# A new order for the work around a 16-head cross-attention loop

### What is the reference?

```python
x = x + L0_xattn(ln(x), ctx)   # 1
x = x + L0_attn(ln(x))         # 2
x = x + L0_ffn(ln(x))          # 3
x = x + L1_xattn(ln(x), ctx)   # 4: 16 heads of 8, relative position bias
x = x + L1_attn(ln(x))         # 5: 8 heads of 128, causal
x = x + L1_ffn(ln(x))          # 6: routed experts

# 4
q = (h @ Wq).reshape(B, S, H, D); k, v = split(ctx @ Wkv)
scores = einsum('bhsd,bhkd->bhsk', q, k) + rel_bias[buckets]
out = einsum('bhsk,bkhd->bshd', softmax(scores), v) @ Wo
# 5
s = causal(rope(q) @ rope(k) / 128); o = softmax(s) @ v
r = einsum('bihd,hdm->bim', o, w_ao)
```

### Which lines change?

The first maxima run two chunks further ahead of the value slots. The maxima row of the next pair is turned at g = 9 instead of 10, behind the value products of that step, and copied by VectorE after two reductions instead of three. Output rows are made for pairs 0 to 3, 4 to 6 and 7 together instead of pair by pair. The products of value and output weights move from the last pair to the place of eight L422 matmuls in the fifth normalisation, into two other banks, and ScalarE copies them. The queries are masked first and split afterwards: seven VectorE operations on the way to the stacked queries become five, each on 128 columns. One `fill("a1")` moves on VectorE; slot `a1` holds only half of a unit ("h"), and the list that VectorE's `fill` goes through is empty for it. Left out of the diff below: the widened buffer `q1f` in place of `q1r`, and the removed tile `q1p`.

```diff
@@ -94,7 +94,8 @@
 MAX_LEAD = 6
 ST_BANKS, MAX_BANKS, PROB_SLOTS = 3, 3, 8
 VALUES_AT = {1: (-5, 0), 5: (0, 4), 9: (4, 8)}
-ROWS_AT, TURN_AT = 5, 10
+ROWS_AT, TURN_AT = 5, 9
+ROW_BATCHES = [(0, 4), (4, 7), (7, 8)]
 
 
 def max_done(hp, g):
@@ -694,7 +694,9 @@
             def turn_max(hp):
                 pe.wait_ge(ready("nm_parts"), hp + 1)
                 if hp >= 2:
-                    pe.wait_ge(ready("o_rows"), hp - 1)
+                    pe.wait_ge(ready("o_acc"), hp - 1)
+                if hp == ROW_BATCHES[0][1] + 1:
+                    pe.wait_ge(ready("o_rows"), 1)
                 pe.transpose(PS[96:96 + ONES, 6 + hp % 2, 256:320].bitcast(BF16), nmp[:, hp % 2, 0:ONES], bc("bident"))\
                     .then_inc(ready("nm_row_ps"), 1)
 
@@ -730,26 +732,28 @@
                                    stop=(g == 12 or (g == 11 and i > 0)))
                 mm.then_inc(ready("pv"), 1)
 
-            def output_rows(hp):
-
-                pe.wait_ge(ready("o_acc"), hp + 1)
-                pe.matmul(PS[:, 6 + hp % 2, 128:145], oacc[:, hp, :], co("sumsel"), start=True, stop=True).then_inc(ready("o_rows_ps"), 1)
+            def output_rows(n):
+
+                a, b = ROW_BATCHES[n]
+                pe.wait_ge(ready("o_acc"), b)
+                for i, hp in enumerate(range(a, b)):
+                    mm = pe.matmul(PS[:, 6 + (b - 1) % 2, 128 + 17 * i:145 + 17 * i], oacc[:, hp, :], co("sumsel"), start=True, stop=True)
+                mm.then_inc(ready("o_rows_ps"), 1)
 
             def value_output_weights(h):
 
 
                 if h == 0:
                     pe.wait_ge(ready("wattn_in"), 64)
-                    pe.wait_ge(ready("part_max"), NC * PAIRS)
-                pe.matmul(PS[:, h % 2, (h // 2) * 128:(h // 2) * 128 + 128], WAVT[:, h * 128:h * 128 + 128],
+                pe.matmul(PS[:, 2 + h % 2, (h // 2) * 128:(h // 2) * 128 + 128], WAVT[:, h * 128:h * 128 + 128],
                           WAO[:, h * 128:h * 128 + 128], start=True, stop=True).then_inc(ready("wvo_ps"), 1)
 
             pe.wait_ge(ready("part_low"), len(SPLIT_COLS))
             pe.wait_ge(ready("near_id"), 5)
             for n in range(NC):
                 max_scores(0, n)
-                if n % 2 == 0 and n < 12:
-                    fill(f"m{n // 2}")
+                if n % 2 == 0 and n >= 2:
+                    fill(f"m{n // 2 - 1}")
                 if n >= 11:
                     keep_clock(1, 7)
 
@@ -770,23 +774,23 @@
                         keep_clock(1, 7)
                     for k in range(max_done(hp, g), max_done(hp, g + 1)):
                         max_scores(*divmod(k, NC))
-                    if g == ROWS_AT and hp >= 1:
-                        output_rows(hp - 1)
-                    if g == TURN_AT and hp + 1 < PAIRS:
-                        turn_max(hp + 1)
+                    if g == ROWS_AT:
+                        for n, (_, b) in enumerate(ROW_BATCHES):
+                            if b == hp:
+                                output_rows(n)
                     if g in VALUES_AT:
                         for k in range(*VALUES_AT[g]):
                             if NC * hp + k >= 0:
                                 probs_values(*divmod(NC * hp + k, NC))
-                    if hp == PAIRS - 1 and 1 <= g <= H1:
-                        value_output_weights(g - 1)
+                    if g == TURN_AT and hp + 1 < PAIRS:
+                        turn_max(hp + 1)
             for g in range(8, NC):
                 probs_values(PAIRS - 1, g)
-            pe.wait_ge(ready("wvo"), 2)
+            pe.wait_ge(ready("part_max"), NC * PAIRS)
             keep_clock(1, 3)
-            output_rows(PAIRS - 1)
+            output_rows(2)
             keep_clock(2, 3)
-            pe.wait_ge(ready("o_rows"), PAIRS)
+            pe.wait_ge(ready("o_rows"), 3)
             pe.transpose(PS[:, 0, 0:128], on1[:, :], ident).then_inc(ready("o1T_ps"), 1)
             keep_clock(1, 3)
             pe.wait_ge(ready("o1T"), 1)
@@ -795,9 +799,10 @@
             mm.then_inc(ready("dx_ps"), 1)
 
 
-            keep_clock(8, 3)
+            for h in range(H1):
+                value_output_weights(h)
             transpose_xn(pe, 4)
-            keep_clock(1, 3)
+            keep_clock(1, 6)
             pe.wait_ge(ready("xnT"), 5)
             pe.wait_ge(ready("wattn_in"), 64)
             for n in range(2):
@@ -806,6 +811,7 @@
                 mm = pe.matmul(PS[64:128, n, :], xnT[:, 0, :], WAK[:, c], start=True, stop=True)
                 mm.then_inc(ready("qk1_ps"), 1)
 
+            pe.wait_ge(ready("wvo"), 2)
             for e in range(2):
                 mm = pe.matmul(PS[64 * e:64 * e + 64, 2, :], xnT[:, 0, :], WVO[:, e * 512:e * 512 + 512], start=True, stop=True)
             mm.then_inc(ready("vw_ps"), 1)
@@ -977,6 +983,9 @@
                 ac.activation(Pr[:, k % PROB_SLOTS, 0:w], PS[:, MAX_BANKS + k % ST_BANKS, 0:w], ACT.Exp).then_inc(ready("probs"), 1)
 
 
+            for e in range(2):
+                ac.wait_ge(ready("wvo_ps"), H1 - 1 + e)
+                ac.activation(WVO[:, e * 512:e * 512 + 512], PS[:, 2 + e, :], ACT.Copy).then_inc(ready("wvo"), 1)
             ac.wait_ge(ready("vw_ps"), 1)
             ac.activation(e_vw, PS[:, 2, :], ACT.Copy).then_inc(ready("vw"), 1)
             ac.wait_ge(ready("qkT1_ps"), 1)
@@ -1158,11 +1167,10 @@
                 ve.tensor_tensor(out=xs[i], in0=PS[0:T, bank, 0:D], in1=xs[i - 1], op=ALU.add).then_inc(ready("x"), 1)
 
             residual(1, 2)
-            fill("a1")
             fill("a2")
 
 
-            normalise(ve, 1)
+            normalise(ve, 1, between=lambda: fill("a1"))
             fill("a3")
             ve.wait_ge(ready("const_in"), 32)
             ve.wait_ge(ready("qkv_ps"), 1)
@@ -1265,18 +1273,16 @@
 
             normalise(ve, 3)
             ve.wait_ge(ready("q1_ps"), 1)
-            ve.tensor_copy(q1p[:, 0, :], PS[:, 0, 0:T]).then_inc(chain, one())
-            settle()
-            ve.tensor_tensor(out=q1r[:, 0, :], in0=PS[:, 0, 0:T], in1=q1p[:, 0, :], op=ALU.subtract).then_inc(chain, one())
-            settle()
-            ve.tensor_copy(q1p[:, 1, :], q1r[:, 0, :]).then_inc(chain, one())
-            settle()
-            ve.tensor_tensor(out=q1p[:, 2, :], in0=q1r[:, 0, :], in1=q1p[:, 1, :], op=ALU.subtract).then_inc(chain, one())
-            settle()
-
-            for part in range(3):
-                ve.tensor_tensor(out=q1m[:, part, :].rearrange("p (a t) -> p a t", a=2), in0=bcast(q1p[:, part, :], 2),
-                                 in1=co("qmask").rearrange("p (a t) -> p a t", a=2), op=ALU.mult).then_inc(ready("q1_masked"), 1)
+            ve.tensor_tensor(out=q1f[:, 0, :].rearrange("p (a t) -> p a t", a=2), in0=bcast(PS[:, 0, 0:T], 2),
+                             in1=co("qmask").rearrange("p (a t) -> p a t", a=2), op=ALU.mult).then_inc(chain, one())
+            settle()
+            ve.tensor_copy(q1m[:, 0, :], q1f[:, 0, :]).then_inc(ready("q1_masked"), 1)
+            ve.wait_ge(ready("q1_masked"), 1)
+            ve.tensor_tensor(out=q1f[:, 1, :], in0=q1f[:, 0, :], in1=q1m[:, 0, :], op=ALU.subtract).then_inc(chain, one())
+            settle()
+            ve.tensor_copy(q1m[:, 1, :], q1f[:, 1, :]).then_inc(ready("q1_masked"), 1)
+            ve.wait_ge(ready("q1_masked"), 2)
+            ve.tensor_tensor(out=q1m[:, 2, :], in0=q1f[:, 1, :], in1=q1m[:, 1, :], op=ALU.subtract).then_inc(ready("q1_masked"), 1)
             ve.wait_ge(ready("q6_ps"), 1)
             ve.tensor_copy(Q6[0:KR, 0:256], PS[0:KR, 0, 0:256]).then_inc(ready("q6_first"), 1)
 
@@ -1290,13 +1296,22 @@
                 ve.wait_ge(ready("pv"), 13 * (hp + 1))
                 ve.tensor_copy(oacc[:, hp, :], PS[:, 6 + hp % 2, 0:128]).then_inc(ready("o_acc"), 1)
 
-            def output_rows(hp):
-
-                ve.wait_ge(ready("o_rows_ps"), hp + 1)
-                ve.reciprocal(col[:, 40:41], PS[:, 6 + hp % 2, 144:145]).then_inc(chain, one())
+            def output_rows(n):
+
+                a, b = ROW_BATCHES[n]
+                rows = PS[:, 6 + (b - 1) % 2, 128:128 + 17 * (b - a)].rearrange("p (n c) -> p n c", c=17)
+                o = on1[:, a * 16:b * 16].rearrange("p (n c) -> p n c", c=16)
+                ve.wait_ge(ready("o_rows_ps"), n + 1)
+                ve.reciprocal(col[:, 40:40 + b - a], rows[:, :, 16]).then_inc(chain, one())
                 settle()
-                ve.scalar_tensor_tensor(out=on1[:, hp * 16:hp * 16 + 16], in0=PS[:, 6 + hp % 2, 128:144], scalar=col[:, 40:41],
-                                        in1=co("h2mask"), op0=ALU.mult, op1=ALU.mult).then_inc(ready("o_rows"), 1)
+                if b - a == 1:
+                    ve.scalar_tensor_tensor(out=on1[:, a * 16:b * 16], in0=rows[:, 0, 0:16], scalar=col[:, 40:41],
+                                            in1=co("h2mask"), op0=ALU.mult, op1=ALU.mult).then_inc(ready("o_rows"), 1)
+                    return
```

(21 more changed lines are left out.)

### Where does the old version spend its time?

The page is one execution under the profiler, slowest core; times in us unless marked ns, Lnnn a source line. Parts: engine busy times, 40 slices in busy tenths (PEclk is TensorE's granted clock), DMA queues, the critical chain, the costliest instruction groups (busy, mean ns, idle before and its releaser), DMA issues.

```text
span 200.3 us, 5481 instructions
## 1 busy us (share of the span) xinstructions
PE 186.8 (93%) x2264; PEld 120.2 (60%) x2264; DVE 136.0 (68%) x378; ACT 97.8 (49%) x203; POOL 26.2 (13%) x38
## 2 busy tenths in 40 slices
PE   7998999989989899999999999999999998988993
PEld 2465864334648587466858676767677863344372
DVE  1588546867645559899898989898983134764931
ACT  3246205565544465267565656566668550200940
POOL 2170011747542100000000000000000001201000
PEclk9999999999999999999999999999999999999999
DMA  6999999175957667767986159950000000000000
GB/s 216 417 322 290 373 429 389 24 229 195 259 225 180 235 175 206 207 171 241 371 216 186 52 152 305 422 244 3 2 3 3 0 3 0 0 3 0 0 3 7
DMA packets 15288, 33.84 MB, mean 169 GB/s; under 512 B 2064, under 2 KB 8528, under 8 KB 14481
## 3 DMA queue, kind: packets, MB, share of 16 engines
q1 hardware_dynamic: 15120, 33.37, 51.5%
q10 hardware_dynamic: 144, 0.13, 0.3%
HBM read 28.64 MB, written 4.85 MB: 167 GB/s over the span
## 4 chain that ended last, share of the span: by engine, by line
PE 58%; DVE 26%; issue 7%; ACT 6%; POOL 1%; POOLq 0%; DVEq 0%; ACTq 0%
DVE mx L1306 11%; PE PS L728 9%; PE PS L712 8%; PE PS L685 6%; PE PS L462 5%; PE PS L457 4%; PE PS L422 4%; PE PS L516 3%; PE PS L864 2%; DVE cols L1090 2%; PE PS L504 1%; PE PS L744 1%; DVE bias_tiles L1050 1%; ACT ctxN L999 1%; PE PS L615 1%
## 5 line engine op out<-in xcount | busy, mean ns | idle before, releaser
L977 ACT ACTIVATE f<-PS 128x512 f32<-128x512 f32 (+1 forms) x104 | 52.9, 574 | 31.8 <-PE PS L712 30.9
L1306 DVE TENSOR_REDUCE mx<-PS 128x1 f32<-128x512 f32 (+1 forms) x104 | 62.9, 653 | 7.3 <-PE PS L685 6.2
L422 PE MATMUL PS<-zeros 128*128 128x512 bf16 x93 | 27.6, 411 | 1.1 <-POOL ones_row L349 1.1
L728 PE MATMUL PS<-f,v_ones 128*17 128x128 f32 x784 | 27.5, 274 | 0.1
L728 PEld LDWEIGHTS PS<-f,v_ones 128*17 128x17 f32 x784 | 20.2, 97 | 4.8 <-issue 3.2
L712 PE MATMUL PS<-q_stacked,k_parts 99*128 99x128 bf16 x196 | 19.6, 219 | 1.2 <-DVE q_stacked L1286 0.9
L712 PE MATMUL PS<-q_stacked,ctxN 99*128 99x128 bf16 x196 | 19.7, 219 | 0.9 <-DVE q_stacked L1286 0.6
L337 POOL TENSOR_TENSOR rstd<-vareps,first_sb 64x1 f32<-64x1 f32 x6 | 3.3, 546 | 121.0 <-DVE vareps L402 111.8
L685 PE MATMUL PS<-k_parts,q_stacked 96*128 96x512 bf16 (+1 forms) x52 | 18.8, 369 | 0.0
L685 PE MATMUL PS<-ctxN,q_stacked 96*128 96x512 bf16 (+1 forms) x52 | 18.0, 369 | 0.6 <-DVE mx L1306 0.2
L712 PEld LDWEIGHTS PS<-q_stacked,ctxN 99*128 99x128 bf16 x196 | 13.4, 97 | 7.4 <-issue 2.7
(11 more groups left out here) (287 smaller groups left out, 260.0 us busy)
## 6 DMA issues: line engine op xcount, KB each, us to landing
f<-f_dram SPq DMA_DIRECT2D x2, 2048.0 KB, 13.8
ctxT<-ctx_t_dram SPq DMA_DIRECT2D x5, 512.0 KB, 7.1
ctxN<-ctx_n_dram SPq DMA_DIRECT2D x5, 512.0 KB, 7.3
ctxT<-up_dram SPq DMA_DIRECT2D x2, 1024.0 KB, 7.8
scratch<-down_dram SPq DMA_DIRECT2D x2, 1024.0 KB, 9.3
k_rows<-k_parts SPq DMA_DIRECT2D x3, 640.0 KB, 6.2
k_parts<-k_rows SPq DMA_DIRECT2D x12, 144.0 KB
k_rows<-k_parts SPq DMA_DIRECT2D x3, 512.0 KB, 6.2
```

What stands on the lines that cost most here:

```text
L422: pe.matmul(PS[:, bank, :], zeros[:, :], zeros[:, :].unsqueeze(1).to_broadcast([128, 4, 128]), start=True, stop=True)
L728: mm = pe.matmul(PS[32 * i:32 * i + 17, 6 + hp % 2, 0:128], VX[:, 4 * g + i, hp, :], Pr[:, k % PROB_SLOTS, i * 128:i * 128 + 128], start=( ...
L977: ac.activation(Pr[:, k % PROB_SLOTS, 0:w], PS[:, MAX_BANKS + k % ST_BANKS, 0:w], ACT.Exp).then_inc(ready("probs"), 1)
L1306: ve.tensor_reduce(mx1[:, b, n:n + 1], PS[:, k % MAX_BANKS, 0:w], X, ALU.max).then_inc(ready("part_max"), 1)
```

### How long did it take before?

| | |
|---|---|
| time, median of 3 | 201.87 us |
| time of the profiled execution | 202.17 us, span 200.3 us |
| TensorE busy | 186.8 us (93%) |
| VectorE busy | 136.0 us (68%) |
| ScalarE busy | 97.8 us (49%) |
| GpSimd busy | 26.2 us (13%) |
| granted TensorE clock | 0.9 or more of full speed in every slice |
| the 104 maxima over score chunks (VectorE, L1306) | 62.9 us |
| the 104 exponentials (ScalarE, L977) | 52.9 us |
| matmuls that only keep TensorE running (L422) | 27.6 us |

### What was predicted before the run?

TensorE and VectorE were both nearly full in the pair loop, TensorE bounding it once its wait went. Gains 2.3 + 1.7 - 0.1 + 0.9 + 0.3 = 5.1 us off 201.87 gave 196.8 us, range 195.2 to 198.6.

### Did it help?

The kernel now needs 1.6% less time.

The changed kernel takes 198.71 us (median; 198.26 to 198.93), beside 201.94 us for the kernel before on the same chip: a ratio of 0.9837, 95% interval 0.9815 to 0.9858. It is 3.2 us faster, where 5.1 us were forecast, and lies just outside the range (195.2 to 198.6). The gain is 1.6%: where a change counts as faster from 2% on, this is "same", to which the forecast gave 0.03. The two profiled executions, 202.17 and 198.61 us, lie 3.56 us apart.

A forecast was written before the change was run, and what follows sets the result against it.

The forecast's parts named there:

- first maxima: Before the pair loop: scores two chunks ahead remove most of VectorE's waits behind value slots, until TensorE binds; 0.9 us.
- turn of the maxima row: Loop over pairs: an earlier turn removes TensorE's wait before the first transposed scores, 0.33 us for each of seven, 2.3 us.
- weight products: Last pair: moving eight fp32 products out gains 1.7 us; in the fifth normalisation, replacing idle matmuls, they cost 0.1 us.
- batches of output rows: Pair loop and last pair: output rows made for several pairs together; no cost entered in the sum.
- Masking ahead of splitting: Query split at the start of block 4: five dependent operations take 1.4 us instead of 1.71, 0.3 us gained, TensorE waiting.
- The slot that moves on VectorE: Moved value slot on VectorE: empty, so it gives nothing.
- the way to a slower kernel: Loop stays 10.2 us per pair through VectorE and batched rows, weight products delay the transpose over 2 us; 202.5 us; slower 0.03.

### Why the prediction missed: right in direction, too large by the batches and the first maxima

The measured outcome is 3.2 us faster (201.94 to 198.71 us; 3.56 us between the profiled executions). Its main cause is the shorter period of the loop over pairs of heads, by an early turn of the maxima row (at g = 9 instead of 10) and by the output-row operations that left it: an ordinary pair fell from 10.21 to 9.58 us. The second is the move of the weight products out of the last pair: put back alone, they made the trace 1.47 us longer. The steps that failed are the batches of output rows, which the sum held at nothing and which took 1.87 us, and the first maxima, which gave 0.28 us instead of 0.9.

The pair in four parts, each from start to start on TensorE: from the first group of value products of a pair to its third (at g = 9), from there to the last scores for the maxima, from these to the first transposed scores of the next pair, and on to that pair's first value products. The third row is the changed kernel with the turn put back to g = 10, the second with the output rows made pair by pair.

| us | to the third products | to the last scores | into the next pair | to its products | pair |
|---|---|---|---|---|---|
| before | 6.12 | 2.20 | 0.70 | 1.19 | 10.21 |
| early turn, rows pair by pair | 6.11 | 2.04 | 0.26 | 1.64 | 10.05 |
| late turn, rows in batches | 5.98 | 2.21 | 0.46 | 1.19 | 9.84 |
| changed: both | 5.99 | 2.01 | 0.22 | 1.38 | 9.60 |
| changed: pair with four rows | 6.78 | 2.31 | 0.26 | 1.65 | 11.00 |

- **The turn of the maxima row, forecast 2.3 us for seven turns.** It gave more, 3.45 us, before the price of the batches: 0.26 us up to pair 1 and 3.19 from there to pair 7. The forecast counted only TensorE's idle time ahead of the first transposed scores (0.33 us a pair), after which TensorE was to have no more to give. The table shows the rest. The step into the next pair lost 0.48 us. The turn itself costs TensorE 0.19 us less right behind the value products, and only the early turn does that. The row matmul that left the pair gave 0.13 us, though it lasts 0.29. Against these 0.80 us stand 0.19 us in which TensorE waits for a bank of scores that VectorE has to release, so that TensorE alone doesn't bound the pair even now. The two parts of the change are worth 0.37 (batches) and 0.15 us (early turn) alone and 0.63 together: the early turn alone shortened the step, but lost 0.45 us to waits for banks, of which the batches took 0.26 away.
- **The batches of output rows, forecast at nothing.** This is the step left out of the sum. The pair that has the four row matmuls took 11.00 us instead of 9.58: 0.79 us for the matmuls, and 0.6 us because the three row operations of VectorE hold up the maxima and the turn. So 1.42 us of the loop's gain went there and 2.03 us were left of the 3.45. With all seven early rows made in the last pair, this pair too took 9.58 us. The batch of three in the last pair cost a further 0.45 us, shown by making them pair by pair (last stretch 13.45 us instead of 13.90).
- **The weight products, forecast 1.7 less 0.1 us.** Near: 1.47 us. Without them TensorE twice waits 0.24 us for an exponential in the last pair, as the forecast had expected. In their new place they took from 163.40 to 165.45 us, and the normalised input that the next transpose needs was ready at 165.50 us, so they cost nothing there. The last stretch as a whole gained only 1.01 us, because of the three rows.
- **The first maxima, forecast 0.9 us.** Here the size failed too: 0.28 us, shown by putting the value slots of these scores back in their old places. The forecast took VectorE's wait of 0.96 us for the gain. VectorE was indeed done 1.0 us sooner (of which 0.16 us by an earlier start), but the transposition of the row stood in TensorE's queue behind its last value unit, the wait for its copy and two idle matmuls. Without those two the first stretch fell by 0.44 us more.
- **Masking ahead of splitting, forecast 0.3 us.** Right: 1.71 to 1.46 us on VectorE, and TensorE, which waits for it, began its products 0.24 us sooner after the start of block 4 (2.34 instead of 2.58 us). This is read from the traces; no run put the old split back.
- **The slot that moves on VectorE, which is empty, forecast at nothing.** Nothing shows in the two traces, in which block 4 begins at 66.73 and 66.81 us; no run put it back.

From 5.1 us, the batches take 1.87 (1.42 and 0.45), the first maxima 0.62, the weights 0.13 and the split 0.06, and the turns give 1.15 more than forecast: together 1.53 us less, which leaves the 3.56 us of the traces. That the total came within 0.11 us of the range is in part luck: a gain counted too small and a price not counted stood against each other. The last 0.3 us between the traces and the medians are within the interval of the ratio. The touched work doesn't account for them; how much two executions of equal code differ shows ahead of it: block 4 began at 66.73 us in the profile before, 66.81 in the one after, and anywhere from 66.17 to 66.47 in six further variants whose code up to there is that of the changed kernel.

Of the way to a slower kernel that the forecast named, the batched operations did hold up the maxima, but in one pair only. The weight products didn't hold up the transpose behind the normalisation.

### What carries over to other kernels?

When the gap on the fullest engine of a loop closes, compare start times and not busy times: the kernel here has TensorE busy in 9.60 of 9.60 us and still waits 0.19 us a pair for VectorE. A small instruction is worth what the starts around it move, which can be less than its length: an output-row matmul of 0.29 us cost its pair 0.13 us, and each further one beside it 0.22. Work that is gathered into one iteration comes back there with its dependent operations; put it where the queue is not full, or keep it out of the way of the next turn. And when an engine is made to finish sooner, look in the queue of the engine that must take its result over: here VectorE was done 1.0 us sooner and the turn came 0.45 us sooner.

### What did the runs show of the hardware that was not expected?

- Two reliefs of one handover gave more together than apart. The early turn alone gave 0.15 us a pair, the batching alone 0.37, both 0.63: each left a part of the wait for the copied row, or for a bank behind it, that only the other removed.
- The last pair does not hide further row matmuls under ScalarE. Ahead of one group of them ScalarE stood idle for 0.53 us with one row matmul in the pair, 0.98 with three and 1.87 with seven, and the last stretch took 13.45, 13.90 and 14.79 us.
- Eight fp32 products of 128 x 128 took 2.05 us back to back, and the last pair lost only 1.47 us without them: in their place TensorE waited twice 0.24 us for an exponential.
- Equal code before block 4 reached its start between 66.17 and 66.81 us in seven profiled executions, so that a difference of 0.3 us has to be read from a fixed event in the trace.
